# A decoder layer on one core: low parts of the weights by adding DMAs, and a gated product that stays in PSUM

## The chip, the cores and the metric

The kernel runs on one core of a Trainium2 chip. The metric is device microseconds of one execution; the kernel before takes 178.0 us (median of 3 runs, 177.92 to 179.31). An engine's instructions run in order, and engines wait for each other on semaphores. TensorE multiplies, VectorE (DVE) and ScalarE (ACT) work elementwise, GpSimd (POOL) too but without access to PSUM, and SyncE (SP) issues DMAs.

## The reference

One post-norm decoder layer over 2 sequences of 512 tokens of 128 features, in float32:

```
x  = layernorm(x + linear_attention(x))         # phi = elu + 1, 16 heads
x  = layernorm(x + cross_attention(x, ctx))     # 154 context tokens, masked softmax, 16 heads
y  = sum over experts e of comb[t,e] * (fc2_e @ (gelu(g_e) * xh_e * geglu_mult_e) + b2_e)   # 15 experts, top 3
ys = fc2_s @ (gelu(g_s) * xh_s * mult_s) + b2_s                      # shared expert, two halves of 128
x  = layernorm(x + y + ys)
```

`xh_e` and `g_e` are the two halves of `fc1_e @ x + fc1_b_e`; `geglu_mult` is one factor per hidden feature.

## The kernel before, in words

**Split products.** The feed-forward part is computed in the `fp32r` form with three products for one: each operand is split in a high part (the operand rounded to `fp32r`) and a low part (the rest), and hi x hi, hi x lo and lo x hi are added in PSUM. Weights live in `w1_sb`, `w2_sb` as loaded, and as `w1hi`, `w1lo`, `w2hi`, `w2lo`.

**How the weights are split.** SP loads `w1` in two parts (units 0 to 11, and 12 to 16) and `w2` in one (lines 278 to 282). GpSimd multiplies `w2` by the per-feature factor (line 754, 17 instructions, signal `w2m_ready`). ACT copies `w1` and then `w2` to the hi tiles in four instructions each (lines 1174 to 1181). GpSimd subtracts: `w1lo = w1 - w1hi` (line 744, 17 instructions: six, then the residuals `y2` and `x1b` of lines 761 and 764, then eleven), then zeroes `on` (line 769), then `w2lo = w2 - w2hi` (line 749, 17 instructions). After that it only has the gate products of the feed-forward part (line 779).

**The attention stage around it.** TensorE computes scores in pairs (`scores`, line 434), VectorE takes row maxima (`maxima`, line 880) and, between the maxima, pieces of other work: the casts of the router's weights (lines 981 to 984), the first layer norm's apply for the second half, and after maxima 11 and 12 the second layer norm of the four tiles that attend to nothing (`second_norm`, `second_apply`, whose helper is `apply`, line 843). TensorE then computes the transposed scores (`scores_T`, line 478), and ACT takes exponents of them (`probabilities`, line 1131); ACT reaches these only after all its weight copies. TensorE's next scores wait for the maxima of earlier ones (line 443), and its next transposed scores for the exponents (line 485).

**The feed-forward loop.** 34 items: 2 sequences times 17 units (2 of the shared expert, 15 experts). For item n TensorE does `fc1(n)` (line 611), three matmuls of 512 columns for the gate half into bank `n % 2` and three for the value half into bank `2 + n % 2`, then `fc2(n - 3)` (line 625), three matmuls into the output bank. Between them:

- ACT: `gl = gelu(gate half + bias)` (line 1212)
- GpSimd, experts only: `gl = gl * comb` (line 779), `comb` broadcast from memory by SP in slots
- VectorE: `a = (value half + bias) * gl` (line 1029), from the bank to the SBUF tile `a`
- ACT: `ahi = a` rounded (line 1218)
- VectorE: `alo = a - ahi` (line 1034), one item later than `a` in VectorE's order

The value half of item n waits for `a` of item n - 2, and `fc2(n - 3)` waits for `alo` of item n - 3. Between the items, at fixed numbers (`HK`), stand the output projection, layer norm, router and gates of the second sequence, and at items 15 and 20 transposes. The last layer norm reads transposes in banks 6 and 7.

Of the kernel before, what the change touches and what calls it, by code (L numbers as in the profile page):

```python
# [51 lines left out]
def build(nc, x, xT, ctxT, wA, boA, wqs, wks, bqs, bks, wv, bv, wo, wop, boX, gateT, w1T, b1, mult,  # L52
          w2T, b2, comb_dram, out):
    with ExitStack() as ctx:
# [124 lines left out]
        a = eq  # L179
# [15 lines left out]
                 "g_hi g_lo lg_mm lg_ready top_ready vals_ready rep_ready sel_ready dl_ready el_ready em_ready zs_ready s3_ready dn_ready "  # L195
                 "rd_ready comb_ready cT_mm cT_ready comb_stored0 comb_stored1 "
                 "w2m_ready w1hi_ready w1lo_ready w2hi_ready w2lo_ready g_mm h_mm gelu_done gc_ready a_ready ahi_ready alo_ready fc2_mm "
                 "yT_ready yt_mm y3_ready st3_done mv3_ready lnv3_done rstd3_ready res_ready stored").split()
# [17 lines left out]
        LGBANK = [0, 6]  # L216
# [92 lines left out]
        def _(pe):  # L309
# [338 lines left out]
            def y_transposes(s):  # L648
                for k in range(TPB):
# [3 lines left out]
                    r = nc.tensor.transpose(bank[6 + s][:, k * P:(k + 1) * P], yT[:, s, k * P:(k + 1) * P], ident[:])  # L653
# [29 lines left out]
        def _(pool):  # L683
# [62 lines left out]
            def w2lo_stage(u):  # L746

                pool.wait_ge(S["w2hi_ready"], min(u // 4, 3) + 1)
                pool.tensor_tensor(w2lo[:, u, :], w2_sb[:, u, :], w2hi[:, u, :].bitcast(F32), ALU.subtract).then_inc(S["w2lo_ready"], 1)

            pool.wait_ge(S["ld_w2"], 16)
# [4 lines left out]
            for u in range(6):  # L756
                w1lo_stage(u)
# [552 lines left out]
```

## Time and profile before

| what | value |
|---|---|
| median of the runs | 178.0 us |
| span of the profiled execution (first to last instruction) | 175.9 us |
| mean granted TensorE clock, share of full | 0.867 |
| PE, DVE, ACT, POOL busy | 153.6, 118.5, 90.0, 84.3 us |
| chain that ended last | PE 63%, DVE 16%, issue 11%, POOL 5%, DMA 2%, ACT 2% |
| feed-forward stage, first fc1 to the end of the last fc2 | 83.1 to 169.3 us |

The page does not give the profiled execution's own time beside its span. Busy times overlap; what an engine costs is read from the stage in which others wait for it. A DVE or POOL record can contain the time in which the instruction stood although its inputs were there. Matmul records overlap: three that follow each other start 0.23 us apart at full clock, while each lasts 0.39.

### The profile page before, as it was taken

Reading aid. Unit: us, or ns where it says so; the run is one execution under the profiler, and the core shown is the slowest. Engines: PE = TensorE matmul, PEld = TensorE weight load, DVE = VectorE, ACT = ScalarE, POOL = GpSimd, SP = SyncE. Lnnn points to the kernel's source line nnn. Section 1 sums busy time; section 2 is a strip of 40 time slices with the busy share of each in tenths; the row PEclk is TensorE's granted clock in tenths of the full one; section 3 lists DMA queues with packets and bytes.
Section 4 is the critical chain, followed back from the end, with each engine's and each line's share of the span. In section 5 each row is a group of like instructions: output and inputs, shape, how many; then the busy total and the mean of one; then the engine's idle time right before and its main releaser. Section 6 shows DMA issues by size and latency. Waiting matters only on the chain.

```text
span 175.9 us, 2648 instructions
## 1 busy us (share of the span) xinstructions
PE 153.6 (87%) x867; PEld 107.7 (61%) x867; DVE 118.5 (67%) x285; ACT 90.0 (51%) x183; POOL 84.3 (48%) x128
## 2 busy tenths in 40 slices
PE   7998956877938999999998889999999999999750
PEld 2776943534525568685875666777687877777330
DVE  0385599995696210705457996999764799998973
ACT  2355735951320245246398765666456556665731
POOL 8508719949999400000025507555504765555400
PEclk9999999855555555569999999999999999999997
DMA  5689255000000000003302422431070233431022
GB/s 151 171 230 348 74 237 156 0 0 0 4 0 0 0 4 0 0 11 128 113 15 61 156 70 60 132 112 54 28 221 26 95 141 118 123 124 34 2 60 60
DMA packets 9433, 14.59 MB, mean 83 GB/s; under 512 B 1566, under 2 KB 4398, under 8 KB 9164
## 3 DMA queue, kind: packets, MB, share of 16 engines
q1 hardware_dynamic: 9132, 13.90, 25.3%
q10 hardware_dynamic: 288, 0.52, 1.0%
q8 instruction: 7, 0.11, 0.3%
q14 instruction: 6, 0.05, 0.1%
HBM read 13.84 MB, written 0.59 MB: 82 GB/s over the span
## 4 chain that ended last, share of the span: by engine, by line
PE 63%; DVE 16%; issue 11%; POOL 5%; DMA 2%; ACT 2%; DVEq 0%; POOLq 0%
PE bank L621 6%; PE bank L623 6%; PE bank L622 6%; PE bank L632 5%; POOL ek L779 5%; PE bank L634 3%; PE bank L633 3%; PE bank L516 3%; PE bank L490 3%; DVE xb L845 2%; PE bank L322 2%; PE bank L315 2%; PE bank L503 2%; PE bank L474 2%; DMA pT<-comb_d 2%
## 5 line engine op out<-in xcount | busy, mean ns | idle before, releaser
L779 POOL TENSOR_TENSOR ek<-ek,pT 128x512 f32<-128x512 f32 x30 | 40.1, 1338 | 66.1 <-ACT ek L1066 66.1
L1034 DVE TENSOR_TENSOR alo<-late,stacks 128x512 fp32r<-128x512 f32 x34 | 39.0, 1147 | 0.8 <-ACT stacks L1066 0.7
L1029 DVE SCALAR_TENSOR_TENSOR late<-bank,b_sb,ek 128x512 f32<-128x512 f32 x34 | 25.5, 750 | 12.3 <-POOL ek L779 5.8
L1066 ACT ACTIVATE ek<-bank,b_sb 128x512 f32<-128x512 f32 x34 | 23.3, 685 | 13.5 <-PE bank L623 13.5
L1066 ACT ACTIVATE stacks<-late 128x512 fp32r<-128x512 f32 x34 | 21.4, 630 | 15.1 <-DVE late L1029 15.0
L621 PE MATMUL bank<-x2hi,w1hi 128*128 128x512 f32 x68 | 27.7, 407 | 1.4 <-DVE late L1029 1.4
L623 PE MATMUL bank<-x2hi,w1lo 128*128 128x512 f32 x68 | 26.8, 395 | 0.0
L622 PE MATMUL bank<-x2lo,w1hi 128*128 128x512 f32 x68 | 26.7, 393 | 0.0
L1066 ACT ACTIVATE pT<-bank 128x308 f32<-128x308 f32 (+1 forms) x32 | 7.4, 302 | 20.6 <-PE bank L503 20.6
L632 PE MATMUL bank<-stacks,w2hi 128*128 128x512 f32 x34 | 15.1, 444 | 2.6 <-DVE alo L1034 2.5
L621 PEld LDWEIGHTS bank<-x2hi,w1hi 128*128 128x128 f32 x68 | 12.8, 188 | 6.8 <-DVE late L1029 2.7
L623 PEld LDWEIGHTS bank<-x2hi,w1lo 128*128 128x128 f32 x68 | 12.8, 188 | 3.0
L622 PEld LDWEIGHTS bank<-x2lo,w1hi 128*128 128x128 f32 x68 | 12.8, 188 | 2.6
L634 PE MATMUL bank<-stacks,w2lo 128*128 128x512 f32 x34 | 13.5, 396 | 0.0
L633 PE MATMUL bank<-alo,w2hi 128*128 128x512 f32 x34 | 13.4, 393 | 0.0
L632 PEld LDWEIGHTS bank<-stacks,w2hi 128*128 128x128 f32 x34 | 6.4, 187 | 10.2 <-DVE alo L1034 5.8
L744 POOL TENSOR_TENSOR w1lo<-early,w1hi 128x256 fp32r<-128x256 f32 x17 | 11.7, 723 | 0.0
L450 PE MATMUL bank<-stacks 32*128 32x154 f32 x32 | 4.9, 394 | 6.6 <-DVE mB L885 5.2
L884 DVE TENSOR_REDUCE mA<-bank 128x2 f32<-128x308 f32 x16 | 7.4, 465 | 4.6 <-PE bank L465 4.6
L450 PEld LDWEIGHTS bank<-stacks 32*128 32x128 f32 x32 | 3.4, 260 | 9.7 <-DVE mB L885 6.2
L754 POOL TENSOR_TENSOR late<-late,mult_sb 128x128 f32<-128x128 f32 x17 | 7.1, 454 | 4.2 <-DMA late<-w2T_d 4.2
L845 DVE TENSOR_SCALAR xb<-x_sb,mv,rstd 128x128 f32<-128x128 f32 x8 | 5.7, 958 | 2.8 <-ACT rstd L1066 2.8
(182 smaller groups left out, 276.7 us busy)
## 6 DMA issues: line engine op xcount, KB each, us to landing
pT<-comb_d SPq DMA_DIRECT2D x30, 256.0 KB, 3.3
early<-w1T_d SPq DMA_DIRECT2D x1, 1536.0 KB, 6.2
late<-w2T_d SPq DMA_DIRECT2D x1, 1088.0 KB, 4.9
early<-w1T_d SPq DMA_DIRECT2D x1, 640.0 KB, 5.4
early<-xT_d ACTq DMA_DIRECT2D x2, 256.0 KB, 4.5
x_sb<-x_d SPq DMA_DIRECT2D x1, 512.0 KB, 8.6
out_d<-y SPq DMA_DIRECT2D x4, 128.0 KB, 1.8
wA_sb<-wA_d SPq DMA_DIRECT2D x1, 256.0 KB, 4.0
```

The lines of the kernel that those rows point to most:

```text
L621: mm(bk[:], w1hi[:, u, c], x2hi[:, s, :], start=True, stop=False)
L622: mm(bk[:], w1hi[:, u, c], x2lo[:, s, :], start=False, stop=False)
L623: mm(bk[:], w1lo[:, u, c], x2hi[:, s, :], start=False, stop=True).then_inc(S[signal], 1)
L632: mm(o, w2hi[:, u, :], ahi[:, n % R, :], start=False, stop=False, skip_group_check=True)
L633: mm(o, w2hi[:, u, :], alo[:, n % R, :], start=False, stop=False, skip_group_check=True)
L634: mm(o, w2lo[:, u, :], ahi[:, n % R, :], start=False, stop=(u == U - 1), skip_group_check=True)\
L744: pool.tensor_tensor(w1lo[:, u, :], w1_sb[:, u, :], w1hi[:, u, :].bitcast(F32), ALU.subtract).then_inc(S["w1lo_ready"], 1)
L779: pool.tensor_tensor(gl[:, n % 2, :], gl[:, n % 2, :], comb_bc[:, s, e % UPL, :], ALU.mult).then_inc(S["gc_ready"], 1)
L845: dve.tensor_scalar(dst[:, t, :], src(t), mv_[:, t, 0:1], rs[:, t:t + 1], sub_, mul_).then_inc(S[signal], 1)
L1029: dve.scalar_tensor_tensor(out=a[:, n % 2, :], in0=bank[2 + n % 2][:], scalar=b1_sb[:, u, 0:1], in1=gl[:, n % 2, :], op0=add_, op1=mul_).t ...
L1034: dve.tensor_tensor(alo[:, n % R, :], a[:, n % 2, :], ahi[:, n % R, :].bitcast(F32), sub_)\
L1066: return nc.scalar.activation(out, in_, f, **kw)
```

## The change

- **Weight scaling.** `w2` is no longer multiplied by the factor. The factor is applied to `a` instead: ACT's `ahi` gets it as its per-partition scale, and `alo` becomes `a * mult - ahi`.
- **Low parts.** After each hi copy ACT writes `-w` rounded to `fp32r` into the lo tile. GpSimd then issues a DMA that reads the weight from memory again and adds it to the lo tile, so that the lo tile holds `w - w rounded`. There are four for `w1` and two for `w2`: two ahead of the `y2` work, four behind `x1b`, and the memset of `on` after these. TensorE waits for the DMA of an item's group.
- **The gated product.** `a` is written in place over the value half's bank. `ahi` and `alo` are made from the bank. The value half rotates over three banks (2, 3, 6) instead of two, and item n's value half waits for `alo` of item n - 3 instead of `a` of item n - 2.
- **Banks.** The second router's logits move from bank 6 to 5, the last transposes from 6 and 7 to 7 and 4.
- **Semaphores.** The gates' seven semaphores become one counter; `o_copy` waits for ACT's last negated `w1` copy in place of the last `w1lo`. The wait of the first `a` for all `w2lo` goes, since `a` no longer lies over the weights.

```diff
-        a = eq
...
+        W1G = ((0, 4), (4, 8), (8, WA), (WA, U))
+        W2G = ((0, 8), (8, U))
...
-        LGBANK = [0, 6]
+        LGBANK = [0, 5]
+        HBANK = [2, 3, 6]
+        YTBANK = [7, 4]
...
                 if s == 0:
-                    pe.wait_ge(S["w1lo_ready"], u + 1)
+                    pe.wait_ge(S[f"w1lo{group_of(W1G, u)}"], 16)
...
-                    bk = bank[2 * part + n % 2]
-                    if n >= 2:
-
-                        pe.wait_ge(S["gelu_done" if part == 0 else "a_ready"], n - 1)
+                    bk = bank[n % 2] if part == 0 else bank[HBANK[n % 3]]
+                    if part == 0 and n >= 2:
+                        pe.wait_ge(S["gelu_done"], n - 1)
+                    if part == 1 and n == 2:
+                        pe.wait_ge(S["rln_ready"], 4)
+                    if part == 1 and n >= 3:
+                        pe.wait_ge(S["alo_ready"], n - 2)
...
                 if s == 0:
-                    pe.wait_ge(S["w2lo_ready"], u + 1)
+                    pe.wait_ge(S[f"w2lo{group_of(W2G, u)}"], 16)
...
-            def w1lo_stage(u):
-
-                pool.wait_ge(S["w1hi_ready"], min(u // 4, 3) + 1)
-                pool.tensor_tensor(w1lo[:, u, :], w1_sb[:, u, :], w1hi[:, u, :].bitcast(F32), ALU.subtract).then_inc(S["w1lo_ready"], 1)
...
-            for u in range(U):
-                pool.tensor_tensor(w2_sb[:, u, :], w2_sb[:, u, :], mult_sb[:, u:u + 1].broadcast_to([P, D]), ALU.mult)\
-                    .then_inc(S["w2m_ready"], 1)
-            for u in range(6):
-                w1lo_stage(u)
+            def w1lo_add(k):
+
+                u0, u1 = W1G[k]
+                pool.wait_ge(S["w1neg_ready"], k + 1)
+                pool.dma_start(w1lo[:, u0:u1, :], w1T[:, u0:u1, :], accum_op=ALU.add).then_inc(S[f"w1lo{k}"], 16)
+
+            def w2lo_add(k):
+
+                u0, u1 = W2G[k]
+                pool.wait_ge(S["w2neg_ready"], k + 1)
+                pool.dma_start(w2lo[:, u0:u1, :], w2T[:, u0:u1, :], accum_op=ALU.add).then_inc(S[f"w2lo{k}"], 16)
+
+            w1lo_add(0)
+            w1lo_add(1)
...
-            for u in range(6, U):
-                w1lo_stage(u)
-            pool.wait_ge(S["w1lo_ready"], U)
+            w1lo_add(2)
+            w1lo_add(3)
+            w2lo_add(0)
+            w2lo_add(1)
             pool.memset(on[:], 0.0).then_inc(S["c_on0"], 1)
-            for u in range(U):
-                w2lo_stage(u)
...
-                if n >= 2:
-
-                    dve.wait_ge(S["alo_ready"], n - 1)
-                dve.scalar_tensor_tensor(out=a[:, n % 2, :], in0=bank[2 + n % 2][:], scalar=b1_sb[:, u, 0:1],
+                hb = bank[HBANK[n % 3]][:]
+                dve.scalar_tensor_tensor(out=hb, in0=hb, scalar=b1_sb[:, u, 0:1],
                                          in1=gl[:, n % 2, :], op0=add_, op1=mul_).then_inc(S["a_ready"], 1)
...
-                dve.tensor_tensor(alo[:, n % R, :], a[:, n % 2, :], ahi[:, n % R, :].bitcast(F32), sub_)\
-                    .then_inc(S["alo_ready"], 1)
+                dve.scalar_tensor_tensor(out=alo[:, n % R, :], in0=bank[HBANK[n % 3]][:], scalar=mult_sb[:, n % U:n % U + 1],
+                                         in1=ahi[:, n % R, :].bitcast(F32), op0=mul_, op1=sub_).then_inc(S["alo_ready"], 1)
...
-            for k in range(3):
-                A(w1hi[:, 4 * k:4 * k + 4, :], w1_sb[:, 4 * k:4 * k + 4, :], ACT.Copy).then_inc(S["w1hi_ready"], 1)
...
+            for k, (u0, u1) in enumerate(W1G):
+                act.wait_ge(S["ld_w1a" if u1 <= WA else "ld_w1b"], 16)
+                A(w1hi[:, u0:u1, :], w1_sb[:, u0:u1, :], ACT.Copy)
+                A(w1lo[:, u0:u1, :], w1_sb[:, u0:u1, :], ACT.Copy, scale=-1.0).then_inc(S["w1neg_ready"], 1)
+            act.wait_ge(S["ld_w2"], 16)
+            for u0, u1 in W2G:
+                A(w2hi[:, u0:u1, :], w2_sb[:, u0:u1, :], ACT.Copy)
+                A(w2lo[:, u0:u1, :], w2_sb[:, u0:u1, :], ACT.Copy, scale=-1.0).then_inc(S["w2neg_ready"], 1)
...
-                A(ahi[:, n % R, :], a[:, n % 2, :], ACT.Copy).then_inc(S["ahi_ready"], 1)
+                A(ahi[:, n % R, :], bank[HBANK[n % 3]][:], ACT.Copy, scale=mult_sb[:, n % U:n % U + 1]).then_inc(S["ahi_ready"], 1)
```

## Rows read from the trace of the kernel before

**Rows 1.** Busy time by stretch: us, then busy (instructions) of each engine, clock, DMA.

```profile
core 0: us, PE busy (x) PEld busy (x) DVE busy (x) ACT busy (x) POOL busy (x), PEclk, DMA share, GB/s
...
48.30:53.30 5.00, 1.50 (x12) 0.95 (x12) 4.95 (x7) 1.07 (x6) 4.94 (x8) 0.50 0.00 0
...
66.00:76.50 10.50, 10.50 (x80) 7.70 (x79) 3.55 (x24) 4.55 (x18) 0.00 (x0) 0.50 0.00 0
...
110.00:123.00 13.00, 13.00 (x55) 9.44 (x54) 12.20 (x13) 7.94 (x12) 7.50 (x7) 1.00 0.29 100
...
140.70:162.50 21.80, 21.80 (x91) 16.11 (x90) 20.11 (x20) 13.14 (x20) 12.98 (x11) 1.00 0.34 109
```

**Rows 2.** VectorE's timeline in attention: start, us, engine, line, operation, out<-in, count [idle before].

```profile
35.69 0.81 DVE L984 CAST identr<-ident 128x128 fp32r<-128x128 f32 x1
...
48.30 4.45 DVE L845 TENSOR_SCALAR xb<-x_sb,mv,rstd 128x128 f32<-128x128 f32 x4
...
81.26 0.60 DVE L845 TENSOR_SCALAR xb<-x_sb,mv,rstd 128x128 f32<-128x128 f32 x2 [0.92 <-ACT rstd L1066]
```

**Rows 3.** GpSimd's timeline, 39 to 60 us.

```profile
39.44 1.75 POOL L761 TENSOR_TENSOR x_sb<-x,cb 128x128 f32<-128x128 f32 x4 [2.33 <-DVE x L845]
...
42.80 7.55 POOL L744 TENSOR_TENSOR w1lo<-early,w1hi 128x256 fp32r<-128x256 f32 x11
50.41 1.80 POOL L769 MEMSET early<- 128x2048 f32 x1
52.18 7.11 POOL L749 TENSOR_TENSOR w2lo<-late,w2hi 128x128 fp32r<-128x128 f32 x17
```

**Rows 4.** TensorE's timeline: transposed scores 2 and 3, and scores 14 and 15.

```profile
45.03 0.71 PE L490 MATMUL bank<-stacks 32*128 32x154 f32 x4
...
53.31 0.71 PE L450 MATMUL bank<-stacks 32*128 32x154 f32 x4 [3.22 <-DVE mB L885]
```

**Rows 5.** Timeline of the feed-forward loop, without and with a GpSimd product.

```profile
131.79 0.39 PE L621 MATMUL bank<-x2hi,w1hi 128*128 128x512 f32 x1
...
133.88 0.39 PE L621 MATMUL bank<-x2hi,w1hi 128*128 128x512 f32 x1
...
148.98 1.31 POOL L779 TENSOR_TENSOR ek<-ek,pT 128x512 f32<-128x512 f32 x1 [0.98 <-ACT ek L1066]
...
149.34 1.48 DVE L1034 TENSOR_TENSOR alo<-late,stacks 128x512 fp32r<-128x512 f32 x1
```

**Rows 6.** Costliest groups on the page: busy us, mean ns of one, idle before.

```profile
L1034 DVE TENSOR_TENSOR alo<-late,stacks 128x512 fp32r<-128x512 f32 x34 | 39.0, 1147 | 0.8 <-ACT stacks L1066 0.7
L1029 DVE SCALAR_TENSOR_TENSOR late<-bank,b_sb,ek 128x512 f32<-128x512 f32 x34 | 25.5, 750 | 12.3 <-POOL ek L779 5.8
L1066 ACT ACTIVATE ek<-bank,b_sb 128x512 f32<-128x512 f32 x34 | 23.3, 685 | 13.5 <-PE bank L623 13.5
L1066 ACT ACTIVATE stacks<-late 128x512 fp32r<-128x512 f32 x34 | 21.4, 630 | 15.1 <-DVE late L1029 15.0
```

**Rows 7.** ACT's timeline: the weight copies and the first exponents.

```profile
31.40 4.10 ACT L1066 ACTIVATE w1hi<-early 128x1024 fp32r<-128x1024 f32 x4
35.41 2.28 ACT L1066 ACTIVATE w2hi<-late 128x512 fp32r<-128x512 f32 x4
43.50 0.92 ACT L1066 ACTIVATE pT<-bank 128x308 f32<-128x308 f32 x4 [5.81 <-PE bank L503]
```

**Rows 8.** Broadcast loads (size, median us to landing), and the first fc1 matmul.

```profile
pT<-comb_d SPq DMA_DIRECT2D x30, 256.0 KB, 3.3
...
83.08 0.50 PE L621 MATMUL bank<-x2hi,w1hi 128*128 128x512 f32 x1
```

**Rows 9.** TensorE's timeline: item 8's value half.

```profile
105.68 0.50 PE L621 MATMUL bank<-x2hi,w1hi 128*128 128x512 f32 x1 [0.95 <-DVE late L1029]
```

**Rows 10.** Timeline of the tail: the last GpSimd product and the last `a`.

```profile
164.20 1.28 POOL L779 TENSOR_TENSOR ek<-ek,pT 128x512 f32<-128x512 f32 x1 [0.83 <-ACT ek L1066]
...
166.16 0.75 DVE L1029 SCALAR_TENSOR_TENSOR late<-bank,b_sb,ek 128x512 f32<-128x512 f32 x1
```

More of the change, by code:

```diff
@@ L194, in build, with group_of @@
                  "on_ready wox_mm y2_ready st2_done mv2_ready lnv2_done rstd2_ready x2_ready x2T_mm x2hi_ready x2lo_ready "
[L195 to L198, printed above, removed]
+                 "g_hi g_lo lg_mm lg_ready top_ready vals_ready rep_ready dl_ready el_ready gate_sums "
+                 "comb_ready cT_mm cT_ready comb_stored0 comb_stored1 "
+                 "w1neg_ready w2neg_ready w1lo0 w1lo1 w1lo2 w1lo3 w2lo0 w2lo1 g_mm h_mm gelu_done gc_ready a_ready ahi_ready alo_ready fc2_mm "
+                 "yt_mm st3_done mv3_ready lnv3_done rstd3_ready res_ready stored").split()
         S = {n: sem(n) for n in names}
         slot_filled = [[sem(f"slot_filled{s}{j}") for j in range(UPL)] for s in range(B)]
+        W1G = ((0, 4), (4, 8), (8, WA), (WA, U))
+        W2G = ((0, 8), (8, U))
+        def group_of(groups, u):
+            return next(k for k, (u0, u1) in enumerate(groups) if u0 <= u < u1)
         block = ctx.enter_context(nc.Block())
@@ L652, in y_transposes @@
                         pe.wait_ge(S[f"yT{s}_ready"], 1 + (s * k) // 2)
-                    r = nc.tensor.transpose(bank[6 + s][:, k * P:(k + 1) * P], yT[:, s, k * P:(k + 1) * P], ident[:])
+                    r = nc.tensor.transpose(bank[YTBANK[s]][:, k * P:(k + 1) * P], yT[:, s, k * P:(k + 1) * P], ident[:])
                 r.then_inc(S["yt_mm"], 1)
@@ L739, in _ @@
                         .then_inc(S["va_ready"], 1)
-            def w1lo_stage(u):
-                pool.wait_ge(S["w1hi_ready"], min(u // 4, 3) + 1)
-                pool.tensor_tensor(w1lo[:, u, :], w1_sb[:, u, :], w1hi[:, u, :].bitcast(F32), ALU.subtract).then_inc(S["w1lo_ready"], 1)
[L746 to L751, printed above, removed]
-            pool.wait_ge(S["ld_small"], 48)
-            for u in range(U):
-                pool.tensor_tensor(w2_sb[:, u, :], w2_sb[:, u, :], mult_sb[:, u:u + 1].broadcast_to([P, D]), ALU.mult)\
-                    .then_inc(S["w2m_ready"], 1)
-            for u in range(6):
-                w1lo_stage(u)
+            def w1lo_add(k):
[8 more added lines that the diff above has]
+            w1lo_add(1)
             for t in (0, 1, 4, 5):
@@ L1040, in third_norm @@
                 T = range(b * TPB, (b + 1) * TPB)
-                src = lambda t: bank[6 + t // TPB][:, (t % TPB) * P:(t % TPB + 1) * P]
+                src = lambda t: bank[YTBANK[t // TPB]][:, (t % TPB) * P:(t % TPB + 1) * P]
                 stats(src, st3, mv3, T, 4 * b, "st3_done", "mv3_ready")
@@ L1045, in third_apply @@
                 T = range(b * TPB, (b + 1) * TPB)
-                src = lambda t: bank[6 + t // TPB][:, (t % TPB) * P:(t % TPB + 1) * P]
+                src = lambda t: bank[YTBANK[t // TPB]][:, (t % TPB) * P:(t % TPB + 1) * P]
                 dve.wait_ge(S["rstd3_ready"], b + 1)
@@ L1139, in o_copy @@
                 act.wait_ge(S["pv_mm"], 4 * b + 2 * hf + 2)
-                act.wait_ge(S["w1lo_ready"], U)
+                act.wait_ge(S["w1neg_ready"], len(W1G))
                 A(oraw[:, b, 2 * hf:2 * hf + 2, :], bank[4 + hf][:, 0:2 * NS].rearrange("p (u n) -> p u n", u=2), ACT.Copy)                    .then_inc(S["oraw_ready"], 1)
@@ L1172, in den_inverse @@
                         .then_inc(S["rdx_ready"], 1)
-            act.wait_ge(S["ld_w1a"], 16)
-            for k in range(3):
-                A(w1hi[:, 4 * k:4 * k + 4, :], w1_sb[:, 4 * k:4 * k + 4, :], ACT.Copy).then_inc(S["w1hi_ready"], 1)
-            act.wait_ge(S["ld_w1b"], 16)
-            A(w1hi[:, WA:U, :], w1_sb[:, WA:U, :], ACT.Copy).then_inc(S["w1hi_ready"], 1)
-            for k, (u0, u1) in enumerate(((0, 4), (4, 8), (8, WA), (WA, U))):
-                act.wait_ge(S["w2m_ready"], u1)
-                A(w2hi[:, u0:u1, :], w2_sb[:, u0:u1, :], ACT.Copy).then_inc(S["w2hi_ready"], 1)
+            for k, (u0, u1) in enumerate(W1G):
[6 more added lines that the diff above has]
+                A(w2lo[:, u0:u1, :], w2_sb[:, u0:u1, :], ACT.Copy, scale=-1.0).then_inc(S["w2neg_ready"], 1)
             for n in range(16):
```

27 lines of the change are left out of this document (12 added, 15 removed).

## The prediction, made before the changed kernel was run

> **What bounds the kernel now.** I read the busy time by stage first. From 48.3 to 53.3 us TensorE works 1.50 of 5.00 us, while VectorE and GpSimd are busy 4.95 and 4.94 [rows 1]: something holds those two together. In the feed-forward stage it is the other way round: 90 weight loads, nine an item, fill 21.80 us, so an item costs 2.18 us with TensorE always busy [rows 1].
>
> VectorE's timeline then names the stall. The second layer norm's apply for the four attention-free tiles is four instructions and takes 4.45 us; the same operation on the same tile takes 0.60 us for two at 81.26, when GpSimd is silent [rows 2]. GpSimd is never silent in between: `w1lo`, the `on` memset and `w2lo` follow each other from 42.80 to 59.29 [rows 3]. TensorE pays: its scores at 53.31 waited 3.22 us for the maxima behind that apply [rows 4].
>
> In the feed-forward stage the same clash is smaller. Items without a GpSimd product start 2.09 us apart (131.79 and 133.88). Beside the product at 148.98 to 150.29, `alo` lasts 1.48 us, and ends 0.53 us after it [rows 5]; it averages 1.147 us over the kernel. The product line L1029, which reads a bank, stays at its mean of 0.750 [rows 6].
>
> **The change, part by part.**
>
> *GpSimd loses 51 products* (weight scaling, `w1lo`, `w2lo`). Their time is worth nothing by itself; the apply gets free. Four instructions at 0.30 instead of 4.45 in all [rows 2]: 1.20, a gain of 3.25, all of it TensorE's stand [rows 4]. What is late next there is the exponent of the scores, not the apply; see ACT.
>
> *ACT makes the negated copies.* The hi copies take 4.10 and 2.28 us from 31.40; each now has a twin, so ACT is done at 31.40 + 2 x 6.38 = 44.16, or 43.8 if two big `w2` copies cost per column what the `w1` ones do (4.10 us for 4352 columns, 0.94 ns each). The first exponents began at 43.50 after 5.81 us of idling [rows 7]: that cover is used up. Queued behind are the exponents (0.92 us a pair), and TensorE needs the first pair at 45.03 [rows 4]; 43.8 to 44.2 plus 0.92 is 44.7 to 45.1. So I cost it at 0, but nothing gained before 43.8 is kept (the cast at 35.69, 0.81 us beside GpSimd [rows 2], may shrink for nothing), and each further microsecond of ACT would move the chain by one.
>
> *GpSimd's queue.* Six transfers are issued there, two ahead of the adds for `y2`, four behind them, and behind those, waiting for ACT's last copy (about 44), the 1.80 us memset [rows 3]. No row shows such an issue. If the four take under 0.8 us each, the memset ends before the apply starts (about 48): 0. If they are longer, it lies on the apply and costs up to 1.80. I take 0, since the queue is otherwise empty after about 42.9, and keep 1.80 as the other end. `y2` itself ended at 41.19 [rows 3], and its reader, the layer norm, comes after the maxima of scores that TensorE finishes at about 45 [rows 4]: covered by some 4 us.
>
> *The adds must land* before TensorE multiplies by them: item 0 at 83.08 [rows 8], minus 3.3. They start at about 33.5, when ACT has the first pair of copies. Up to the first `w2lo` part they carry 2.75 MB (2.23 of `w1`, 0.52 of `w2`). The slowest row of a plain transfer is 256 KB in 3.3 us [rows 8], 79 GB/s: 35 us, landed at 68. I cost them at 0, hidden by the whole attention stage; no row shows a transfer that adds.
>
> The Trainium skill (SBUF — State Buffer, A bandwidth-pool intuition that's wrong) speaks against this part: a GpSimd-issued transfer of 620 ns took 3100 ns beside a VectorE copy, because its descriptors waited. By an estimate from that page six transfers would land some 15 us later in all, and the sum would be the same.
>
> *The steady feed-forward loop.* `alo` becomes a product-and-subtract from the bank; the nearest row is L1029, the same instruction form, 0.750 beside GpSimd's work or not [rows 6]. Writing `a` into a bank has no row; from 0.6 to 1.0, I take 0.75. The hi copy from a bank with a per-partition factor: 0.685 (gelu, bank and per-partition bias) against 0.630 [rows 6]; ACT has the room. New is the wait: item n's second half needs `alo` of item n-3, one half (3 x 2.09/9 = 0.70 us) earlier than the fc2 that already needed it. Counted from the start of item n's first half: result out at 0.90, gelu 1.59, GpSimd product (1.31 [rows 5]) 2.97, `a` 3.77, then `alo` of item n-1 4.57 with handovers. It is needed at 2 x 2.09 + 0.70 = 4.88. So 0.3 us are left, TensorE bounds, and an item costs 2.09. Gain: ten items at 2.18 and six in 13.0 us (54 loads) [rows 1]: 0.9 + 0.5 = 1.4. An `alo` of up to 1.0 us uses up the 0.3 but no more.
>
> *The uneven items* (0 to 9, with layer norm, router and table loads between) have no such slack. At 105.68 item 8's second half waited for `a` of item 6 [rows 9]; now it waits one VectorE instruction more, 0.75. But the fc2 behind it had to wait for `alo` anyway, and the next `alo`, which GpSimd held, comes sooner. Followed item by item, item 10 starts within 0.1 us of before: -0.1.
>
> *The tail.* The last GpSimd product ends at 165.48, the last `a` starts at 166.16, because the `alo` ahead of it was held [rows 10]. Now it can follow at 165.56: 0.6, less 0.1 for the slower hi copy and `alo`: 0.5.
>
> *At nothing*: the merged semaphore `gate_sums` (same order, same waits), the other banks of router and last transposes, the wait for bank 6 (its reader is done before item 0).
>
> **Sum.** 3.25 + 1.4 - 0.1 + 0.5 = 5.05, say 5.1. Of the profiled execution only the span, 175.9, is shown, so the sum is made against that: 170.8. The median is 178.0, so 2.1 us lie around the span: 172.9.
>
> **Rivals.**
>
> *The adds are late (slower).* If a transfer that reads its destination too runs far below plain ones, item 0's fc2, 7.7 us after 83.08, stands for the first `w2lo`. It decides below 2.75 MB / 54 us = 51 GB/s; at 40 GB/s that part lands at 102, a stand of 15 us: about 188. For it: no row of such a transfer. Against: the slowest row has 79 GB/s. 9%.
>
> *Attention's gain is mostly lost.* The memset or the issues fall on the apply (1.8), or ACT overruns by 1 us: 0.5 to 1.5 of the 3.25 stay, 174.5 to 176.5. For it: ACT's cover is gone to within 0.3. 15%.
>
> *The clock falls in the uneven items.* The clock is 1.00 in the feed-forward windows and 0.50 at 48.3 to 53.3, where TensorE stood two thirds of the time [rows 1]. The new wait leaves TensorE idle 1.7 us at item 8 (0.95 before [rows 9], and 0.75 more). An item at half clock costs 2.09 us more; one or two give 175 to 177. The Trainium skill (TensorE: Matmul & The Clock Gate, HAM oscillation) has idle gaps bring the low clock back; no row here shows a fall inside this stage. 6%.
>
> *The clock comes back sooner.* It is still 0.50 from 66.0 to 76.5 with TensorE always busy [rows 1]. With the stand at 48.3 gone it may return earlier; ten microseconds sooner are worth 4 to 5: 168. Nothing shows that this stand holds it down. 8%.
>
> **How the numbers follow.** Forecast 62%, own range 171 to 175 (the memset's 1.8 above, faster casts and other freed VectorE work below). Leaving out the late adds and the lower half of the early clock, the range is 169.5 to 176.0. About 1% (1.8 us) is what a measurement can tell. Faster: 62 + 8 + 8 of the 15 + 2 of the 6 = 80%. Same: 6 + 4 = 10%. Slower: 9 + 1 = 10%.
>
> **What would show it.** The four applies near 1.2 us in all; ACT's copies ending near 44; TensorE's stand before the last maxima under 0.5 us; `alo` near 0.75 with GpSimd running; items 2.09 apart after the router. Wrong: TensorE waiting on a transfer into `w1lo` or `w2lo`, the exponents late, or a clock under 1.00 between 83 and 165.

## The result, and the profile after

The changed kernel took 168.95 us (median of 4 executions, 168.73 to 172.91) beside 178.66 us for the kernel before; the ratio is 0.947, with a 95% interval of 0.940 to 0.954. Medians in this text hold every execution; the ratios leave disturbed ones out. The forecast was 172.9 us with a range from 169.5: the kernel became faster, as the likeliest case had it, and by more than the range allowed. Run again later, the same kernel gave 0.961 (0.955 to 0.968), an interval that does not touch the first. That difference is the main thing to explain below.

The profiled execution has a span of 167.3 us (175.9 before) and a time of 169.02 us. First the attention. Busy time by stretch of the changed kernel: length, then busy (instructions) of TensorE, its weight loads, VectorE, ACT and GpSimd, then granted clock, DMA share, GB/s.

```profile
core 0: us, PE busy (x) PEld busy (x) DVE busy (x) ACT busy (x) POOL busy (x), PEclk, DMA share, GB/s
47.66:52.66 5.00, 4.43 (x58) 2.29 (x56) 3.18 (x15) 0.92 (x4) 0.00 (x0) 0.50 1.06 212
58.00:64.20 6.20, 6.20 (x61) 3.79 (x59) 0.69 (x1) 2.83 (x11) 0.00 (x0) 0.50 0.01 3
64.30:67.90 3.60, 3.60 (x59) 2.74 (x59) 1.83 (x17) 2.17 (x8) 0.00 (x0) 0.97 0.00 0
68.00:71.10 3.10, 3.10 (x22) 2.29 (x21) 1.62 (x8) 1.81 (x6) 0.00 (x0) 0.50 0.03 5
71.20:76.50 5.30, 5.30 (x54) 3.28 (x52) 2.03 (x8) 2.28 (x8) 0.00 (x0) 0.99 0.21 70
110.00:123.00 13.00, 13.00 (x56) 9.69 (x55) 8.22 (x13) 7.31 (x12) 6.02 (x5) 1.00 0.31 96
134.90:156.70 21.80, 21.76 (x94) 17.32 (x93) 15.06 (x22) 14.61 (x22) 13.57 (x11) 1.00 0.30 98
```

Against [rows 1], GpSimd is silent where the apply runs, and TensorE works 4.43 of 5.00 us there (1.50 before). Between 64 and 76 the clock is no longer 0.50 throughout: it rises at 64.5, falls at 67.9, and at 71.3 it is back for the rest of the attention and the whole feed-forward loop. Before, it rose at 77.9. The fall at 67.9 came with TensorE busy 3.60 of the 3.60 us ahead of it.

The timelines behind it, of VectorE, GpSimd, TensorE and ACT in the changed kernel (start, us, engine, line, operation, count, [idle before]):

```profile
34.80 0.22 DVE L988 CAST identr<-ident 128x128 fp32r<-128x128 f32 x1
...
47.66 1.09 DVE L850 TENSOR_SCALAR xb<-x_sb,mv,rstd 128x128 f32<-128x128 f32 x4
```

```profile
33.65 1.02 POOL L755 DMA_DIRECT2D w1lo<-w1T_d  x1 [11.82 <-ACT w1lo L1065]
...
41.33 1.69 POOL L755 DMA_DIRECT2D w1lo<-w1T_d  x2
42.45 2.34 POOL L761 DMA_DIRECT2D w2lo<-w2T_d  x2
44.27 2.33 POOL L776 MEMSET early<- 128x2048 f32 x1
```

```profile
44.38 0.71 PE L497 MATMUL bank<-stacks 32*128 32x154 f32 x4 [0.77 <-ACT pT L1065]
...
49.31 0.71 PE L457 MATMUL bank<-stacks 32*128 32x154 f32 x4 [0.57 <-DVE mB L890]
```

```profile
42.30 1.15 ACT L1065 ACTIVATE w2lo<-late 128x1152 fp32r<-128x1152 f32 x1
43.35 0.89 ACT L1065 ACTIVATE pT<-bank 128x308 f32<-128x308 f32 x4
```

The apply takes 1.09 us (4.45 in [rows 2]); the memset ends at 46.60, one microsecond ahead of it. ACT finishes its copies at 43.45 and goes straight to the exponents, without the 5.81 us of idling of [rows 7]; TensorE waits 0.77 us for them. The last scores start at 49.31 instead of 53.31 [rows 4]: 4.0 us.

The transfers that add, median us to landing on the page of the changed kernel:

```profile
w1lo<-w1T_d POOLq DMA_DIRECT2D x3, 512.0 KB, 5.9
w1lo<-w1T_d POOLq DMA_DIRECT2D x1, 640.0 KB, 8.9
w2lo<-w2T_d POOLq DMA_DIRECT2D x1, 576.0 KB, 12.3
```

All have landed by about 55, more than 20 us before they are needed. Then the feed-forward loop: groups on the page (mean ns of one, idle before), an item in the steady part, and the tail.

```profile
L784 POOL TENSOR_TENSOR ek<-ek,pT 128x512 f32<-128x512 f32 x30 | 38.7, 1290 | 72.1 <-ACT ek L1065 72.1
L1028 DVE SCALAR_TENSOR_TENSOR bank<-bank,b_sb,ek 128x512 f32<-128x512 f32 x34 | 25.8, 758 | 22.5 <-POOL ek L784 18.8
...
L1033 DVE SCALAR_TENSOR_TENSOR alo<-bank,mult_sb,stacks 128x512 fp32r<-128x512 f32 x34 | 25.3, 743 | 1.0 <-ACT stacks L1065 0.9
L1065 ACT ACTIVATE stacks<-bank,mult_sb 128x512 fp32r<-128x512 f32 x34 | 23.3, 686 | 3.9 <-DVE bank L1028 1.9
```

```profile
141.40 0.74 DVE L1033 SCALAR_TENSOR_TENSOR alo<-bank,mult_sb,stacks 128x512 fp32r<-128x512 f32 x1
141.49 1.30 POOL L784 TENSOR_TENSOR ek<-ek,pT 128x512 f32<-128x512 f32 x1 [0.80 <-ACT ek L1065]
...
156.07 1.28 POOL L784 TENSOR_TENSOR ek<-ek,pT 128x512 f32<-128x512 f32 x1 [0.78 <-ACT ek L1065]
157.39 0.76 DVE L1028 SCALAR_TENSOR_TENSOR bank<-bank,b_sb,ek 128x512 f32<-128x512 f32 x1 [0.65 <-POOL ek L784]
```

`alo` now lasts 0.74 us right beside the GpSimd product, where it took 1.48 [rows 5] and 1.147 on average [rows 6]. GpSimd's products start 2.08 us apart in the steady items. Put against the kernel before, the first GpSimd product starts 6.32 us sooner (83.33 for 89.65), the last 8.13 us sooner (156.07 for 164.20 [rows 10]), and the span is 8.6 us shorter. So 4.0 us come from the attention up to the last scores, 2.3 between there and the first item, 1.8 in the loop and 0.5 at the end.

### The profile page after: what moved, and what is told of

Same layout as the page of the kernel before. It is cut to its first block, busy times and chain, and to the rows that moved or that the text cites. A ratio compares the mean times of both kernels' runs of the same rounds, so it can differ in the third digit from the quotient of the medians.

```text
span 167.3 us, 2604 instructions
## 1 busy us (share of the span) xinstructions
PE 148.9 (89%) x867; PEld 107.3 (64%) x867; DVE 98.9 (59%) x285; ACT 97.4 (58%) x187; POOL 62.4 (37%) x83
## 4 chain that ended last, share of the span: by engine, by line
PE 41%; issue 17%; POOL 12%; DVE 12%; ACT 10%; DMA 5%; POOLq 1%; DVEq 0%
POOL ek L784 12%; DMA pT<-comb_d 4%; PE bank L631 3%; PE bank L329 3%; PE bank L523 3%; PE bank L633 3%; PE bank L632 2%; PE bank L322 2%; ACT w1lo L1065 2%; ACT w1hi L1065 2%; PE bank L497 2%; PE bank L642 2%; PE bank L510 2%; PE bank L644 2%; PE bank L643 2%
## 5 line engine op out<-in xcount | busy, mean ns | idle before, releaser
L784 POOL TENSOR_TENSOR ek<-ek,pT 128x512 f32<-128x512 f32 x30 | 38.7, 1290 | 72.1 <-ACT ek L1065 72.1
L1028 DVE SCALAR_TENSOR_TENSOR bank<-bank,b_sb,ek 128x512 f32<-128x512 f32 x34 | 25.8, 758 | 22.5 <-POOL ek L784 18.8
L1033 DVE SCALAR_TENSOR_TENSOR alo<-bank,mult_sb,stacks 128x512 fp32r<-128x512 f32 x34 | 25.3, 743 | 1.0 <-ACT stacks L1065 0.9
L1065 ACT ACTIVATE stacks<-bank,mult_sb 128x512 fp32r<-128x512 f32 x34 | 23.3, 686 | 3.9 <-DVE bank L1028 1.9
L642 PE MATMUL bank<-stacks,w2hi 128*128 128x512 f32 x34 | 13.7, 404 | 1.2 <-DVE alo L1033 1.1
L755 POOL DMA_DIRECT2D w1lo<-w1T_d x4 | 3.6, 949 | 12.7 <-ACT w1lo L1065 12.7
L1065 ACT ACTIVATE early<-bank 128x256 f32<-128x256 f32 (+2 forms) x10 | 4.4, 437 | 6.1 <-PE bank L527 4.2
L644 PEld LDWEIGHTS bank<-stacks,w2lo 128*128 128x128 f32 x34 | 6.4, 188 | 1.5
L643 PEld LDWEIGHTS bank<-alo,w2hi 128*128 128x128 f32 x34 | 6.4, 189 | 1.4
```

The lines of the kernel that those rows point to most:

```text
L642: mm(o, w2hi[:, u, :], ahi[:, n % R, :], start=False, stop=False, skip_group_check=True)
L643: mm(o, w2hi[:, u, :], alo[:, n % R, :], start=False, stop=False, skip_group_check=True)
L644: mm(o, w2lo[:, u, :], ahi[:, n % R, :], start=False, stop=(u == U - 1), skip_group_check=True)\
L784: pool.tensor_tensor(gl[:, n % 2, :], gl[:, n % 2, :], comb_bc[:, s, e % UPL, :], ALU.mult).then_inc(S["gc_ready"], 1)
L1028: dve.scalar_tensor_tensor(out=hb, in0=hb, scalar=b1_sb[:, u, 0:1], in1=gl[:, n % 2, :], op0=add_, op1=mul_).then_inc(S["a_ready"], 1)
L1033: dve.scalar_tensor_tensor(out=alo[:, n % R, :], in0=bank[HBANK[n % 3]][:], scalar=mult_sb[:, n % U:n % U + 1], in1=ahi[:, n % R, :].bitca ...
```

## The experiments

All times are medians; "the changed kernel" is the one above.

**The two halves.** The weight half alone keeps ACT's copies and the adds, with the loop of before:

```diff
-  bk = bank[n % 2] if part == 0 else bank[HBANK[n % 3]]
...
+  bk = bank[2 * part + n % 2]
...
-  dve.scalar_tensor_tensor(out=hb, in0=hb, ...)
+  dve.scalar_tensor_tensor(out=a[:, n % 2, :], in0=bank[2 + n % 2][:], ...)
...
```

> The weight half of the change alone: ScalarE's twin copies, the adding DMAs and GpSimd without weight work, as in the changed kernel; the feed-forward loop as before (gated product in SBUF, two value banks, its low part from two SBUF operands, with the multiplier applied in it). Theory (the attention's gain is the apply no longer held up by GpSimd, and the feed-forward terms are separate): the four apply operations take about 1.1 us, the last scores start near 49.3 as in the changed kernel, the clock is back before 70, the items stay 2.18 us apart; about 171.5 to 172.5 us. Rival (the earlier clock was luck and not tied to the weights): the last scores near 49.3, the clock back near 76, about 174.5 us. Second rival (the adds and the new value banks only help together): no more than 1 us off the time before, about 177.5 us.

Measured: 172.49 us, ratio 0.964 (0.954 to 0.973). The apply took 1.10 us and the last scores started at 48.56, but in the profiled execution the clock came back only at 73.1. Executions with a mean granted clock of 0.891 took 171.6 and 171.7 us, the profiled one, at 0.872, 173.29.

The feed-forward half alone keeps GpSimd's subtractions and the scaled weights, and takes `alo` from the bank:

```diff
...
-  dve.tensor_tensor(alo[:, n % R, :], a[:, n % 2, :], ahi[...], sub_)
+  dve.tensor_tensor(alo[:, n % R, :], bank[HBANK[n % 3]][:], ahi[...], sub_)
...
```

> The feed-forward half alone: gated product in its PSUM bank, three value banks, the low part taken from there; the weights' low parts and the multiplier by GpSimd as before. Theory: the attention is as before (apply 4.4 us, TensorE stands 3.2 us ahead of the last scores, clock back at 76 to 78), the items come 2.08 to 2.09 us apart, and the tail is 0.5 us shorter; 176 to 176.8 us. Rival (the earlier clock comes from the feed-forward edit or the bank map): about 174 us. Second rival (most of the gain is in the feed-forward loop after all): under 173 us.

Measured: 175.07 us, ratio 0.981 (0.972 to 0.989), a microsecond better than expected: 72.46 us from the first to the last GpSimd product (74.55 before, 72.74 in the changed kernel). Low parts of the activations, the page of the weight half, then of the feed-forward half:

```profile
L1032 DVE SCALAR_TENSOR_TENSOR alo<-late,mult_sb,stacks 128x512 fp32r<-128x512 f32 x34 | 40.0, 1178 | 0.9 <-ACT stacks L1064 0.8
```

```profile
L1036 DVE TENSOR_TENSOR alo<-bank,stacks 128x512 fp32r<-128x512 f32 x34 | 23.2, 681 | 0.8 <-ACT stacks L1068 0.6
```

With two SBUF operands `alo` is held up (1178 ns), with one from a bank it is not (681; the form with the factor in it took 743 in the changed kernel). The Trainium skill (SBUF — State Buffer, Who interferes with whom) states just this: a VectorE instruction with two SBUF inputs contends with a GpSimd instruction that reads SBUF, one with at most one such input, outside VectorE's two-port modes, does not. For `alo` the trace agrees. The apply reads one SBUF tile and two factors per partition, and was held up all the same (4.45 us [rows 2]); in which mode it ran, no run here shows.

**GpSimd's products beside the apply again.**

```diff
   pool.memset(on[:], 0.0).then_inc(S["c_on0"], 1)
+  pool.wait_ge(S["w2neg_ready"], 2)
+  for u in range(U):
+      pool.tensor_tensor(w2_sb[:, u, :], w2_sb[:, u, :], w2hi[:, u, :].bitcast(F32), ALU.subtract)
```

> The changed kernel with 17 dead subtractions on GpSimd (128x128, two SBUF operands, result used by nobody) behind its memset, so that they run beside VectorE's apply again. Theory (GpSimd's two-operand work holds the apply up, and TensorE's stand behind it sends the clock's return back): the apply takes 4 us or more, the last scores start near 52.5 instead of 49.3, the clock is back only after 75; 168.9 + 3.3 + 2.3 = about 174.5 us. Rival (the clock's return does not hang on this stand): the same apply, clock back 3.3 us later than in the changed kernel, about 172.2 us. Second rival (the apply was held up by something else than GpSimd's products): apply 1.1 us, about 169 us.

GpSimd's, VectorE's and TensorE's timeline of this run:

```profile
45.74 7.57 POOL L779 TENSOR_TENSOR late<-late,w2hi 128x128 f32<-128x128 f32 x17
```

```profile
47.36 6.57 DVE L853 TENSOR_SCALAR xb<-x_sb,mv,rstd 128x128 f32<-128x128 f32 x4
```

```profile
54.48 0.71 PE L457 MATMUL bank<-stacks 32*128 32x154 f32 x4 [6.02 <-DVE mB L893]
```

Measured: 177.53 us. Three executions took 177.50 to 177.93 at a mean clock of 0.857 and 0.858, the profiled one among them; one took 174.43 at 0.870, the time that was expected. In the profile the apply lasted until just behind GpSimd's products (53.93 for 53.31), and the last scores came 5.2 us later than in the changed kernel, 2 us later than expected; the clock came back at 81.0. That the stand is GpSimd's doing is shown. Beside the changed kernel at 0.887 (168.95 us) and at its lower clock in the repeated run below (171.0 to 171.3 us), the higher and the lower level here are 5.5 and about 6.3 us longer. The adds landed at the same time in both kernels (209 and 212 GB/s beside the apply), so they are not what holds it up.

**The stand removed by order alone, in the kernel before.**

```diff
-  if n == XN + 1:
-      second_apply((0, 1, 4, 5), 1)
   maxima_split(1, 0)
+  second_apply((0, 1, 4, 5), 1)
```

> The kernel before with one move: VectorE's four apply operations come behind the last maxima and the first half of their split, not ahead of the maxima of scores 12. GpSimd still subtracts beside them. Theory (the 3.2 us stand was only the apply's place on VectorE): the last scores start near 49.7, the apply runs from about 53.5 for 4.4 us, the attended transposes wait about 1.3 us for it; 2.4 us gained there, and if the clock comes back sooner when the stand is gone, 2 more: about 174 us. Rival (clock back where it was): about 176.2 us. Second rival (the held-up apply delays the second half of the split and the transposes by all that was gained): 178 us or more.

Measured: 174.71 us, ratio 0.978 (0.971 to 0.986). TensorE's and VectorE's timeline:

```profile
50.54 0.71 PE L450 MATMUL bank<-stacks 32*128 32x154 f32 x4
```

```profile
53.66 1.72 DVE L845 TENSOR_SCALAR xb<-x_sb,mv,rstd 128x128 f32<-128x128 f32 x4
```

The last scores started 2.8 us sooner than before, and the apply, now beside the `w2lo` products, took only 1.72 us. Of the attention's 4.0 us, 2.8 were to be had by moving two lines.

**The changed kernel again.** No edit.

> The changed kernel unaltered, to see how far the granted clock of whole executions differs from one to the next, and as the measure for the three others of this set. Theory (when the clock comes back is settled anew in each execution, within what the kernel's stands allow): the mean clock falls on two or three levels between 0.84 and 0.89, and the times follow it: about 169 us at 0.887, about 173 us near 0.843. Rival (the clock's return is fixed by the kernel's work alone): all executions within 0.3 us of 168.9 at 0.887.

Measured: 171.9 us, ratio 0.961 (0.955 to 0.968). One execution had a mean granted clock of 0.887 and took 169.38 us; others had 0.868 and 0.869 and took 171.32 and 171.01, and the last three took 172.49 to 172.78 at 0.843 to 0.864. The profiled one (171.32) is the second sort. Up to the router it is the changed kernel as first profiled, within 0.2 us (router at 63.98 for 63.79); its first GpSimd product comes 2.34 us later (85.67 for 83.33). Its windows show why:

```profile
58.00:64.20 6.20, 6.20 (x61) 3.93 (x61) 0.69 (x1) 3.02 (x11) 0.00 (x0) 0.50 0.01 3
...
64.30:73.50 9.20, 9.20 (x79) 7.00 (x78) 3.55 (x24) 3.98 (x14) 0.00 (x0) 0.50 0.01 2
```

The clock stays at 0.50 until 73.6. TensorE's timeline of the first profiled execution, then of this one, names the work near which it rose:

```profile
62.18 2.26 PE L538 MATMUL bank<-early,selD 128*128 128x308 f32 x4
```

```profile
62.37 2.26 PE L538 MATMUL bank<-early,selD 128*128 128x308 f32 x4
...
72.77 2.36 PE L553 MATMUL bank<-wop_sb,early 128*128 128x128 f32 x16
```

In the first it rose at 64.5, where the denominators' broadcast (L538) had just ended and the router's products had begun; in the second the same products ran and it did not; it rose in the output projection (L553). In the kernel before it rose in that projection too (at 77.9, projection from 76.57), and so it did in the profiled executions of the four runs above (73.1 in 71.83 to 74.39 in the weight half). So ending the stand does not by itself bring the return forward, and the early return is something that some executions have. Whether the change makes it likelier is open: 4 of the 10 executions of the changed kernel have a mean clock of 0.887, and none of 46 of the kernel before is above 0.874. The fall differs too: in this execution the clock was at 0.50 from 25.8 to 29.2 and then fell at 36.1, in the first it fell once, at 33.8.

**Two moves in the changed kernel.**

```diff
@@ act
-  act.wait_ge(S["ld_w2"], 16)
-  for u0, u1 in W2G:
-      A(w2hi[:, u0:u1, :], w2_sb[:, u0:u1, :], ACT.Copy)
-      A(w2lo[:, u0:u1, :], w2_sb[:, u0:u1, :], ACT.Copy, scale=-1.0).then_inc(S["w2neg_ready"], 1)
   for n in range(16):
       probabilities(n)
+      if n == 5:
+          act.wait_ge(S["ld_w2"], 16)
+          for u0, u1 in W2G:
...
@@ dve
-  if n == XN + 1:
-      second_apply((0, 1, 4, 5), 1)
   maxima_split(1, 0)
+  second_apply((0, 1, 4, 5), 1)
@@ pool
+  pool.memset(on[:], 0.0).then_inc(S["c_on0"], 1)
   w2lo_add(0)
   w2lo_add(1)
-  pool.memset(on[:], 0.0).then_inc(S["c_on0"], 1)
```

> The changed kernel with two moves: ScalarE copies the second weight matrix behind the sixth exponents, not ahead of the first (its adds are then issued about 10 us later, and GpSimd's memset ahead of them); VectorE's apply comes behind the last maxima and the first half of their split. Theory (4.2 us of copies hold the first exponents up by about 1.2 us, and 0.57 us of TensorE's wait ahead of the last scores is the apply's): the last scores start about 1.5 us sooner (near 47.8), the adds land near 65, far ahead of the first product that needs them; 1.5 us faster at the same clock, about 167.4 us. Rival (the later adds or the copies collide with the exponents 6 and 7, or the clock comes back later): 169 us or more.

Measured: 171.55 us, ratio 0.968 (0.964 to 0.973), beside 171.9 for the unmoved kernel on the same chip. The last scores started at 48.58, 0.9 us sooner than in the profiled execution above, yet the first GpSimd product at 85.65 for 85.67: the clock came back at 74.6 for 73.6. All that was won ahead of the clock's return was lost at it.

**Fillers.** Dead matmuls whose result nobody reads, put where TensorE waits:

```diff
+  def filler(k):
+      for _ in range(k):
+          mm(bank[5][:]..., ident16[:], ident16[:].unsqueeze(1).broadcast_to([P, 4, P]), start=True, stop=True)
+  filler(7)   # ahead of the wait for cb_ready
+  filler(4)   # ahead of the wait for qs_ready, first scores
+  filler(3)   # ahead of scores(4)
```

> The changed kernel with dead matmuls (128x128 bf16 by 512 columns into a bank that holds nothing then) in three of TensorE's waits ahead of the fall of its clock: 7 ahead of the second output projection (idle 1.81 us), 4 ahead of the first scores (1.14 us), 3 ahead of the third pair of scores (0.78 us). They leave the computation alone. Theory (the clock falls at 33.5 because of what TensorE did in the stretch with these waits): the clock stays at 1.0 beyond 38, the scores and maxima come closer together, and 2 us or more are gained: 165 to 167 us. Rival (these three waits don't decide the fall): clock down at 33 to 35 as before, and 0 to 0.5 us lost to the fillers, about 169.3 us.

Measured: 170.8 us, ratio 0.959 (0.954 to 0.965). In the profiled execution the clock fell at 37.3, 1.2 us behind the 36.1 of the unfilled kernel on the same chip. This execution (169.1 us, mean clock 0.897) had the early return as well; the router's products show it, in the repeated run, then here:

```profile
64.92 0.36 PE L576 MATMUL bank<-ghi,x2hi 128*128 128x16 f32 x1
```

```profile
64.83 0.26 PE L585 MATMUL bank<-ghi,x2hi 128*128 128x16 f32 x1
```

Beside the 169.02 and 169.38 us of unfilled executions with an early return, the fillers were worth nothing by themselves.

```diff
+  filler(1)   # ahead of scores(6) and of scores(8)
+  filler(2)   # ahead of max_transposes(0)
+  filler(4)   # ahead of scores_T(0);  filler(2) ahead of scores_T(2) and (4)
```

With these and the two moves:

> The two moves of the order run and dead matmuls in TensorE's waits: the 14 of the run with three fillers, 1 ahead of each of the next two pairs of scores, 2 ahead of the first transposes of the maxima, 4 ahead of the first transposed scores, 2 ahead of each of the next two. Theory (with the waits filled, TensorE keeps or regains its full clock in the attention): mean granted clock above 0.93, last scores near 44 to 45, 10 us less than the changed kernel at best, 160 to 164 us. Rival (the fall comes all the same, and the fillers then run at half clock in front of work that waits for them): the last scores 1 to 3 us later than without fillers, 168 to 172 us.

Measured: 168.15 us, ratio 0.943 (0.936 to 0.949); five of six executions at 0.918 to 0.937. The same fillers in the kernel before, and in the changed kernel without the moves:

> The kernel before with the dead matmuls of the run that filled all waits (7 ahead of the second output projection, 4 ahead of the first scores, 3, 1 and 1 ahead of the next three pairs, 2 ahead of the first transposes of the maxima, 4, 2 and 2 ahead of the first three transposed scores), and no other edit. Theory (the fillers raise the granted clock, whatever the weights do, but the 3.2 us stand behind the held-up apply is unfilled): mean clock 0.88 to 0.90, 1 to 4 us less than before, about 175 us. Rival (the fillers only pay where the stand is gone): 178 us or more at 0.85 to 0.87.

Measured: 179.21 us, ratio 1.008 (1.005 to 1.012): 0.8% slower, at clocks up to 0.879.

> The changed kernel with the same dead matmuls and without the two moves. Theory (fillers raise the clock by themselves): most executions at 0.91 or more, 168 to 169 us. Rival (the two moves are what made the difference in the run with both): 171 us or more at 0.87 to 0.89.

Measured: 172.3 us, ratio 0.972 (0.967 to 0.976), though most executions had 0.90. TensorE's timeline shows what took the gain:

```profile
44.24 0.71 PE L512 MATMUL bank<-stacks 32*128 32x154 f32 x4 [2.27 <-ACT pT L1080]
```

TensorE arrives sooner and waits 2.27 us for exponents that queue behind ACT's weight copies; these scores start at 44.24, hardly before the 44.38 without fillers. Here the two moves together are what makes the clock worth having; they were not tried one by one. With the moves and more filler (5, 3, 2, 2, then 3 and 6):

> The run with the two moves and all waits filled, with more filler: 5 ahead of the first scores (was 4), 2 ahead of each of pairs four and five (1), 3 ahead of the first transposes of the maxima (2), 6 ahead of the first transposed scores (4). Theory (more dense work keeps the clock up in more executions): every execution at 0.92 or more, 165.5 to 167.5 us. Rival (the fillers now cost more than the clock gives): 168.5 to 170 us at the same clocks as with fewer.

Measured: 168.76 us, ratio 0.951 (0.947 to 0.955), all executions at 0.912 to 0.919. In the profiled one the clock held to 48.0 and came back at 71.9, in the output projection.

**A stretch over all rows at one place.**

```diff
   x2_transposes(0, 1)
+  filler(8)
   scores_T(8)
```

> The changed kernel with 8 dead matmuls (128x128 bf16 by 512 columns, 0.43 us each at 1.2 GHz, 3.4 us in all) at one place alone: between the attended transposes and the transposed scores 8, near 57.5, where TensorE has been at half clock since 34 though busy all the time with products of 32 rows. Theory (a stretch of products over all 128 rows brings the clock back, one over 32 rows does not): clock back by 62 to 65 in every execution, all executions within 1.5 us of each other, 169 to 170.5 us. Rival (what the rows of the array do does not matter, as it was busy before too): the clock comes back where it did in the changed kernel, in some executions late, and 3.4 us are lost: 172.5 to 176 us.

Measured: 168.6 us, ratio 0.948 (0.943 to 0.954), all six executions at 0.893 to 0.905, from 168.13 to 171.38 us and so further apart than expected. In its profile, windows and TensorE's timeline:

```profile
58.20:59.60 1.40, 1.40 (x6) 0.56 (x4) 0.78 (x2) 0.60 (x1) 0.00 (x0) 0.50 0.00 0
59.70:69.10 9.40, 9.36 (x133) 6.16 (x131) 2.67 (x23) 4.78 (x19) 0.00 (x0) 1.00 0.01 2
```

```profile
58.21 2.65 PE L322 MATMUL bank<-ident 128*128 128x512 bf16 x8
60.79 0.45 PE L506 MATMUL bank<-stacks 32*128 32x154 f32 x4
```

The clock rises inside the eight products and stays for the 32-row products that follow, which ran at 0.71 us a group before and now at 0.45. The rival is out. What in the eight products does it is not taken apart: they differ from those around them in rows, columns, type and in standing close together, and the broadcast of 2.26 us at 128x128 above did not bring the clock back in the repeated run. The same eight products in the kernel before (on another chip):

> The kernel before with the same 8 dead matmuls ahead of the transposed scores 8, and nothing else. The clock then comes back at the same work in both kernels, in every execution. Theory (apart from the clock the change is worth its 4.0 us in the attention, 1.8 in the feed-forward loop and 0.5 at the end): 168.6 + 6.3 = about 175 us, clock back near 64. Rival (the change is worth the whole 9 us at any clock): 177.5 us or more. Second rival (most of the 9 us were the clock's): under 173 us.

Measured: 175.11 us, ratio 0.986 (0.979 to 0.993), clock back at the end of the stretch:

```profile
62.30:65.10 2.80, 2.80 (x9) 1.06 (x7) 1.00 (x2) 0.60 (x1) 0.00 (x0) 0.50 0.03 6
65.20:74.20 9.00, 8.73 (x131) 5.87 (x129) 2.83 (x23) 5.01 (x20) 0.00 (x0) 0.99 0.00 0
```

So with the clock brought back at the same work in both, the change is worth 175.11 - 168.6 = 6.5 us; by the two ratios it is 0.948/0.986 = 0.962, near the 0.961 of the repeated run. This takes the draw of the clock's return out, but not that of its fall. Half a microsecond of the changed kernel with the eight products, then of the kernel before with them:

```profile
33.00:33.50 0.50, 0.50 (x11) 0.40 (x10) 0.50 (x3) 0.50 (x2) 0.00 (x0) 0.50 0.00 0
```

```profile
33.00:33.50 0.50, 0.17 (x2) 0.00 (x0) 0.50 (x3) 0.50 (x2) 0.18 (x1) 1.00 0.00 0
```

The first had fallen at 25.6 and stayed down, the second did so at 34.6, and the executions of the second lie between 173.25 and 179.26 us. The 6.5 us agree with the 4.0 + 1.8 + 0.5 read from the traces, and are not known more closely than to a microsecond or two.

**Combined.** The moves and the eight products:

> The two moves (ScalarE's copies of the second weight matrix behind the sixth exponents, VectorE's apply behind the last maxima) and the 8 dead matmuls. Theory (the moves bring the attention 0.9 us ahead, and with the clock brought back this is kept): 167.7 us. Rival (the moves are worth nothing at any clock): 168.6 us.

Measured: 167.31 us, ratio 0.943 (0.938 to 0.948): 1.3 us less than without the moves on another chip. The two ratios differ by 0.005 and their intervals overlap, and in the profiled executions the clock fell for the last time before the eight products at 34.7 here and at 25.6 there; so a gain from the moves is likely, as 0.9 us was expected, but not shown. With the larger filler as well:

> The two moves, all of TensorE's waits filled as in the run with more filler, and the 8 dead matmuls at the attended transposes. Theory (the fillers hold the clock to 43 or 48, the burst brings it back near 57 instead of 72, 14 us at full clock for 3.4 us of burst): 164.5 to 166 us at 0.95. Rival (with the clock gone only from 48 on, TensorE's products behind the burst wait for ScalarE and VectorE, and the burst is lost time): 168 to 170 us.

Measured: 165.62 us, ratio 0.935 (0.929 to 0.941), the fastest. Windows of its profiled execution:

```profile
31.00:45.90 14.90, 13.82 (x135) 8.39 (x134) 11.97 (x50) 10.34 (x19) 8.76 (x13) 1.00 0.66 111
46.00:56.10 10.10, 10.10 (x75) 5.63 (x75) 4.17 (x15) 6.62 (x14) 1.92 (x2) 0.50 0.80 146
56.20:66.00 9.80, 9.53 (x136) 6.42 (x135) 3.12 (x24) 5.32 (x21) 0.00 (x0) 1.00 0.13 25
```

The attention is at full clock but for ten microseconds. Two stretches of eight and no other filler:

> The two moves, 8 dead matmuls ahead of the first transposed scores (where TensorE waits 0.96 us for VectorE anyway) and 8 at the attended transposes, no other filler. Theory (a stretch over all rows brings the clock back wherever it stands): clock back near 43, down again where the products of 32 rows and waits follow, back near 57 to 60; mean clock 0.92 or more, 166 to 168 us. Rival (the first burst is too short or too early to hold, 2.4 us lost): 169.5 to 171 us.

Measured: 169.05 us, ratio 0.954 (0.948 to 0.960). The clock did as the theory said (up at 43.4, down at 46.8, up at 60.4), and yet it was 1.7 us slower than with one stretch: the first cost more than 3.4 microseconds of full clock gave back, and the mean clock of the profiled execution, 0.916, is hardly above the 0.914 with one.

## Why the prediction was too high

The mechanism of the change was right in each part, and the sum missed by 172.9 - 168.95 = 3.95 us, the most of it in a case that the prediction gave 8%.

**The clock, 2.3 us: the step that failed.** The sum has no term for the clock: it let it come back at the work at which it did before. The prediction gave "the clock comes back sooner" 8%, and left the lower half of that case out of the range. The changed kernel, run again, shows both ends: 169.38 us at 0.887 and 171.0 to 171.3 at 0.868 and 0.869. The first measurement caught mostly the former (three of four executions at 0.887). That is the luck of the draw: with the late return the forecast would be 1.0 to 1.9 us too high, and the time inside its range. The prediction also asked the wrong question. It tied the return to the stand at 48 us; but with the stand gone by order alone (174.71 us), the clock came back in the output projection as before, and the windows show it at 0.50 in 58.0 to 64.2 with TensorE busy 6.20 of 6.20 us. Why some executions have the early return stays open. The Trainium skill (TensorE: Matmul & The Clock Gate, HAM oscillation) puts the low clock down to idle gaps; the profile shows none in this stretch, nor in the 3.60 us ahead of the fall at 67.9, so here the measurement decides. [Rows 1] held the hint: "still 0.50 with TensorE always busy" should have led to the question which products were running when it rose.

**The attention, 4.0 for 3.25: mis-sized.** The apply went from 4.45 to 1.09, as costed. The other 0.65 was ruled out by ACT "done at 43.8 to 44.2" and TensorE's need at 45.03 [rows 4, 7]. ACT was done at 43.45, its copies 0.95 us apart where they last 1.04, and the earlier end of the maxima's stage (GpSimd's silence again, `identr` 0.22 for 0.81 us) was kept in part. That ACT's cover was gone was right, and became the next bound: TensorE's 0.77 us of waiting here, 2.27 with fillers.

**The loop, 1.8 for 1.3: mis-sized.** The last ten items gave 1.04 us, as forecast within 0.2; the first steady stretch, with the transposes behind it (products at 103.16 to 126.36), gave 0.76 rather than 0.5; the uneven items gained and lost nothing (-0.1 forecast), though TensorE waited for `alo` there, 1.60 us where [rows 9] had 0.95:

```profile
100.00 0.50 PE L631 MATMUL bank<-x2hi,w1hi 128*128 128x512 f32 x1 [1.60 <-DVE alo L1033]
```

**The tail** gave 0.5, as forecast. The remaining 0.4 us is what lies around the span: 2.1 us was taken from the median, and the changed kernel's own is 169.02 - 167.3 = 1.7.

**At nothing, and rightly:** the memset (over one microsecond ahead of the apply; it took 2.33 us, the two issues before it 2.34 together, so the cover was thin), the landing of the adds (5.9 us for 512 KB, 89 GB/s, near the 79 that the prediction took from [rows 8]), the other banks. Late adds, lost attention and a clock falling inside the loop did not come.

Still open: what decides in which executions the clock rises already behind the denominators' broadcast; and why the apply beside the same 128x128 products took 1.72 us in one order and 6.57 in another.

## What to carry to other kernels

Before pricing an edit, read the granted clock along the span and name the products in which it rises: whatever is won ahead of that point at 1.2 GHz is kept only if the rise moves with it, so a forecast needs the rise as a case of its own, with its price, and a measurement needs the clock of each execution beside its time. To learn what an edit is worth, bring the clock back at the same work in both kernels, and look where it fell in each. And when an engine's idle time hides a new cost to within a few tenths, it is the next bound; look at once for work on it that can move behind the critical step, and for moves that need no new code.

## What the runs showed that was not expected

- TensorE may be busy throughout and stay at 1.2 GHz: 6.20 of 6.20 us at 0.50, about half of it with products over 32 or fewer of the array's rows or columns, the rest over 128 by 128. Eight 128x128 bf16 products by 512 columns brought 2.4 GHz back in each of the five profiled executions that had them at that place, and it then held through the same small products (59.7 to 69.1 at 1.00). It does not always hold there: without the eight it fell in them at 67.9.
- A full clock is not time won: 0.90 and 172.3 us with ACT's copies in the way, 0.92 and 168.15 with the same fillers and the two moves.
- Transfers that add to SBUF and are issued by GpSimd cost 0.85 to 1.2 us of GpSimd each to issue and ran beside VectorE's apply at 212 GB/s without lengthening it (1.09 us).
